# A transfer of 127 partitions made as one of 112 and one of 15

**Profiler page.** How to read it: one execution, slowest core, us unless ns; L and a number is a source line. 1 busy time by engine, 2 the same in 40 slices (tenths; PEclk the granted TensorE clock), 3 DMA queues, 4 the chain that set the end, 5 groups by cost and what they waited for, 6 DMA issues and landing times.

```text
span 1656.6 us, 27068 instructions
## 1 busy us (share of the span) xinstructions
PE 1517.1 (92%) x9146; PEld 956.9 (58%) x9146; DVE 945.2 (57%) x2599; ACT 842.7 (51%) x2040; POOL 444.3 (27%) x316
## 2 busy tenths in 40 slices
PE   6899999864999992999998988999999999999988
PEld 5566667653666661465665555565656565655654
DVE  5488878962111112556557687575756566667541
ACT  3687877631222221466665655556465646464632
POOL 5203030632000004400001443333424334343200
PEclk9999999986999996999999999999999999999999
DMA  4896000424111121340000100000000000000000
GB/s 105 284 348 227 1 1 14 151 81 187 49 45 47 46 83 59 99 140 14 14 1 14 52 4 4 4 4 4 4 4 9 10 4 17 4 30 4 29 14 19
DMA packets 73593, 92.40 MB, mean 56 GB/s; under 512 B 6350, under 2 KB 64788, under 8 KB 73460
## 3 DMA queue, kind: packets, MB, share of 16 engines
q1 hardware_dynamic: 67748, 75.07, 13.6%
q0 software_dynamic: 5712, 15.61, 3.1%
HBM read 39.68 MB, written 48.89 MB: 53 GB/s over the span
## 4 chain that ended last, share of the span: by engine, by line
PE 43%; DVE 10%; issue 4%; ACT 3%; POOL 1%; DMA 0%; ACTq 0%; DVEq 0%; POOLq 0%
PE pair L2007 9%; PE pair L1975 6%; PE pair L1891 5%; PE pair L1922 5%; PE pair L1902 4%; PE pair L1990 3%; PE pair L1942 3%; PE pair L2015 3%; DVE local_prob L1511 2%; DVE xn L1569 2%; ACT local_prob L1685 2%; PE pair L1984 1%; PE pair L1948 1%; DVE sb_w L1528 1%; DVE local_prob L1490 1%
## 5 line engine op out<-in xcount | busy, mean ns | idle before, releaser
L641 DVE TENSOR_TENSOR_SCAN sb_prod<-big,scan_floor 128x128 f32<-128x128 f32 (+3 forms) x256 | 208.5, 879 | 32.3 <-ACT big L717 16.0
L1694 ACT ACTIVATE local_probT<-pair 128x512 f32<-128x512 f32 x192 | 111.4, 593 | 208.8 <-PE pair L1902 207.8
L1685 ACT ACTIVATE local_prob<-local_prob,local_neg_max 128x256 f32<-128x256 f32 (+3 forms) x384 | 190.3, 500 | 22.5 <-DVE local_neg_max L1490 22.1
L1398 POOL TENSOR_TENSOR local_rnorm<-local_norm_sq,half 128x16 f32<-128x16 f32 x32 | 93.2, 2912 | 382.1 <-DVE local_norm_sq L1542 382.1
L2007 PE MATMUL pair<-local_probT,big 128*128 128x512 f32 (+1 forms) x352 | 159.6, 603 | 3.2 <-ACT local_probT L1772 3.2
L1074 PE MATMUL pair<-big,moe_x_inT 128*128 x312 | 149.2, 602 | 0.6 <-ACT moe_x_inT L1039 0.6
L1902 PEld LDWEIGHTS pair<-ident,local_prob 128*128 128x128 f32 x768 | 86.4, 142 | 70.1 <-issue 54.1
L1902 PE MATMUL pair<-ident,local_prob 128*128 128x128 f32 x768 | 118.5, 281 | 4.4 <-DVE local_prob L1506 2.5
L1511 DVE TENSOR_TENSOR local_prob<-local_prob,local_inv 128x512 f32<-128x512 f32 (+1 forms) x128 | 119.0, 930 | 4.4
L1019 DVE TENSOR_TENSOR moe_hidden<-pair,moe_act_gate 128x512 f32<-128x512 f32 x39 | 27.0, 692 | 162.0 <-PE pair L1074 162.0
L717 ACT ACTIVATE big<-pair 128x128 f32<-128x128 f32 (+3 forms) x256 | 98.4, 446 | 33.0 <-PE pair L801 31.5
(11 more groups left out here) (235 smaller groups left out, 2802.8 us busy)
## 6 DMA issues: line engine op xcount, KB each, us to landing
moe_in<-sb_zero SPq DMA_DIRECT2D x1, 17280.0 KB, 53.0
moe_out<-sb_zero SPq DMA_DIRECT2D x1, 17280.0 KB, 103.3
big<-w SPq DMA_DIRECT2D x8, 1024.0 KB, 12.0
moe_x_in<-moe_in SPq DMA_DIRECT2D x39, 128.0 KB, 2.0
moe_out<-moe_y_out POOLq DMA_DIRECT2D x39, 128.0 KB, 2.0
big<-w SPq DMA_DIRECT2D x8, 512.0 KB, 7.5
big<-wqkv SPq DMA_DIRECT2D x2, 1536.0 KB, 6.8
big<-w SPq DMA_DIRECT2D x4, 640.0 KB
```

What stands on the lines that cost most here:

```text
L641: dve.tensor_tensor_scan(prod[s % 2][:, qd, 0:w][:, ::-1], keep[s % 2][:, qd, 0:w][:, ::-1], scan_floor[:, N - w:N][:, ::-1], 0.0, ALU.mul ...
L1685: last = act.activation(own, own, ACT.Exp, bias=neg_max[:, a % 2, hd:hd + 1], scale=-1.0, accum_out=sums[:, a % 2, hd:hd + 1])
L1694: act.activation(probT[:, k, :], RING[SLOT["t", no] % 3], ACT.Copy).then_inc(turned_sb, 1)
```

**Old kernel.**

| what | value |
|---|---|
| median of three runs | 1655.83 us (1654.2 to 1658.17) |
| the profiled execution | 1658.19 us, span in the trace 1656.6 us |
| PE busy | 1517.1 us, 92% |
| DVE, ACT, POOL busy | 945.2, 842.7, 444.3 us |
| DMA, 16 transfers local_prob<-h | 127.0 KB each |
| DMA, 8 transfers out<-h | 256.0 KB each, 2.4 us from issue to landing |
| DMA, 4 transfers local_prob<-moe_in | 512.0 KB each, 4.3 us from issue to landing |
| share of PE L2007, L2015 in the chain that ended last | 9%, 3% |

**Reference program.**

```python
def shift_token(t):                       # the right half of each token comes from the token before it
    t1, t2 = jnp.split(t, 2, axis=-1)
    t2 = jnp.pad(t2, ((0, 0), (1, 0), (0, 0)))[:, :-1]
    return jnp.concatenate([t1, t2], axis=-1)

h = embed(x)
h = h + stick_breaking_attention(_layernorm(h))
h = h + mixture_of_experts(_layernorm(h))      # 8 experts, top 2
h = h + causal_attention(_layernorm(h))        # rms norm, gates
y = _layernorm(h)
for l in range(2):                             # the local layers
    x = y
    qkv = shift_token(x) @ wqkv[l]             # 8 heads, width 64
    # l2norm, scales, rotary positions, attention in a window of 128 keys
    x = x + local_attention(q, k, v) @ wo[l]
    g = shift_token(x)
    mu, var = g.mean(-1), g.var(-1)
    g = (g - mu) / jnp.sqrt(var + 1e-05) * ln_g[l] + ln_b[l]
    a, b = jnp.split(g @ w1[l] + b1[l], 2, axis=-1)
    y = x + (a * jax.nn.gelu(b, approximate=False)) @ w2[l] + b2[l]
out = h + y
```

**Modification.** The transfer of 127 partitions becomes two, of partitions 0 to 111 and 112 to 126 of the source. The semaphore that VectorE waits for gets 48 per half of a job in place of 32. The bytes moved are the same.

```diff
+    SHIFT_ROWS = [(0, P - 16), (P - 16, P - 1)]
+
...
                     if j >= 1:
                         sp.wait_ge(normed, 4 * (2 * (j - 1) + u + 1))
-                    sp.dma_start(shifted[1:P, t0:t0 + T // 2, :],
-                                 h[0:P - 1, b * T + t0:b * T + t0 + T // 2, P:2 * P]).then_inc(shift_done[u], 16)
+                    for p0, p1 in SHIFT_ROWS:
+                        sp.dma_start(shifted[p0 + 1:p1 + 1, t0:t0 + T // 2, :],
+                                     h[p0:p1, b * T + t0:b * T + t0 + T // 2, P:2 * P]).then_inc(shift_done[u], 16)
                     sp.dma_start(shifted[0:1, t1:t0 + T // 2, :],
                                  h[P - 1:P, b * T + t1 - 1:b * T + t0 + T // 2 - 1, P:2 * P]).then_inc(shift_done[u], 16)
...
                 def shifted_half(j, u):
...
-                    dve.wait_ge(shift_done[u], 32 * (j + 1))
+                    dve.wait_ge(shift_done[u], 48 * (j + 1))
```

**Predicted.** TensorE, almost without gaps in the local layers, was taken as the bound, with one exposed transfer wait at the end. Gains of 4.9 us (wait) and 1.5 us (clock) sum to 6.4 us: 1649.5 us, range 1646.5 to 1653.5.

**Outcome.** Change in run time: -0.29%.

The changed kernel took 1653.99 us in the median of 17 runs (1641.89 to 1655.86); the kernel before, run beside it 17 times, took 1657.3 us (1649.45 to 1662.53). The ratio is 0.9971 with a 95% interval of 0.9959 to 0.9983: 4.8 us of 1655.83, somewhere between 2.8 and 6.8. The kernel before scatters by 13 us from run to run and the changed one by 14, so most of what follows is read from one short stretch of the traces, which differs by 3 us at most between traces of the same instructions.

A forecast was written before the change was run, and what follows sets the result against it.

The forecast's parts named there:

- Only the last transfer of 16 is waited for: Local layers: VectorE waited once, 5.7 us, for the last half of the last job; nobody waits for the 15 earlier transfers.
- 127 rows sit on one engine and 112 spread: Moved halves: 127 rows use one DMA engine of 16, at 21 GB/s; 112 rows spread over all.
- The strongest other side, a hold paid per row whatever the engines: At the tail a third issue only adds its 0.7 us, giving 1656.5 us; no separate chance given.
- TensorE resumes 4.9 us sooner: After the last transfer, TensorE resumes near 1612.3 instead of 1617.2, a gain of 4.9 us.
- A gap of 1.8 us probably spares most of that: Last job: a shorter TensorE gap avoids most of the half-clock cost on about 4.5 us of matmuls; counted as 1.5 us.
- 6.4 had been summed: Total gain forecast: 4.9 us from TensorE resuming sooner plus 1.5 us from clock.
- The ceiling set for it, 2.3 us: Most that the shorter TensorE gap in the last job could gain in clock: 2.3 us.

**Why the prediction was right in its direction, and the term that it had wrong.**

The main cause of the measured 4.8 us (ratio 0.9971, 0.9959 to 0.9983) is one wait in the last job. A transfer of 127 partitions ran on one DMA engine of 16 and reached VectorE 8.88 us after its issue; made as 112 and 15 it takes 3.35 us. The last stretch runs from VectorE's last addition of attention output, which releases the last transfers, to its last addition of all. With filler matmuls in both kernels, and TensorE's granted clock at 1.00 in both, it fell from 46.24 to 41.24 us, 5.00 us for the transfer alone.

- **Only the last transfer of 16 is waited for: right.** The prediction took it from a single wait of VectorE of 5.7 us in the local layers. With only the last transfer split, the kernel took 0.996 of before (0.9943 to 0.9977); with all but the last split, 1.0 (0.9986 to 1.0015).
- **127 rows sit on one engine and 112 spread: right.** It was read from a DMA share of 0.07 at 21 GB/s while the transfer ran. With the cut at 113 and 14 rows in place of 112 and 15, the wait was back at 5.20 us, the share at 0.07 and the time at 1.0003 of before. The Trainium skill, DMA: Bandwidth & Descriptors, section Why a DMA increments its semaphore by 16 and not by 1, says that the engines used are the largest number up to 16 that divides the slowest dimension of both sides, and gives 127 partitions as a case of one engine; by that rule 113 takes one as well and 112 takes 16. The traces agree, with 0.07 for 127 and for 113, and 0.58 at 146 GB/s in the half microsecond after the change in which the 112 and 15 partitions moved and the store behind them had not been issued.
- **The strongest other side, a hold paid per row whatever the engines: refuted.** All 254 rows still move in the changed kernel; the three issues take 1.60 and 0.67 us, where the second issue alone was held for 4.71 us before.
- **TensorE resumes 4.9 us sooner: right.** It was 5.06 us, from 12.41 to 7.35 us after the last attention addition. It is this close in part by luck. The prediction had TensorE resume at 1612.3, 7.1 us after the issue at 1605.22: 4.0 us to the statistics and 3.1 us from there to the first transpose. Measured were 3.35 and 3.55 us, 6.9 us in all, so two misses nearly cancel. The second is longer because the transfer no longer sets the start alone: the statistics start at 1610.68, but the centering, next in VectorE's order, also stands behind an addition that waits for TensorE's matmuls until 1612.64. By that order a still faster transfer would bring nothing here; no run tried one.
- **"A gap of 1.8 us probably spares most of that", counted as 1.5 us gained: this is the term that failed.** In the trace of the change the gap was 1.63 us and the clock fell all the same, to 0.50 from about 1615.3 to 1622.2. The four transposes gained 0.46 us and the gate and up matmuls behind them lost 1.07 us (21.08 to 22.15), so the term was a loss of 0.6 us in that trace, and the stretch gained 4.45 us where 6.4 had been summed. In another trace with the same gaps, of the kernel with only the last transfer split, the clock stayed at 1.00, the same matmuls took 19.12 us and the stretch was 7.47 us shorter than before: there the term was a gain of 2.4 us. What is left of the idle time is enough for the clock to fall in one execution and not in another, so the term is not one number. The ceiling set for it, 2.3 us, was near: filling the long gap of the kernel before took 2.55 us off the stretch.
- **The time.** 1649.5 us was forecast, in a range of 1646.5 to 1653.5; 1655.83 us by the ratio is 1651.0. The plain medians of the larger set of runs are 1657.3 and 1653.99, as the kernel before came out 1.5 us higher there than in its first three runs; 1653.99 lies 0.5 us above the range. The interval of the gain, 2.8 to 6.8 us, still holds the 6.4 that was summed, so it is the traces and not the whole runs that show the term to be off.

The missing 2 us of that trace were sought by filling the gaps with matmuls that nobody reads. With 1.88 and 1.25 us of them the changed kernel ran at 1.00, its gate and up matmuls took 19.15 us and its last stretch 41.24 us, at a ratio of 0.9943 (0.9926 to 0.996). One trace without filling stayed at 1.00 too, so this one does not show by itself that the filling kept the clock up. The long gap is clearer: without filling the clock fell in all three traces that have it, and with filling it stayed at 1.00 in the one taken.

How often the clock falls behind the short gaps was not measured; without filling there is one trace with the fall and one without. Also open is what holds the issue of a transfer behind one that sits on one engine.

**What to carry to other kernels.**

Look at how many DMA engines a transfer keeps busy before asking how many bytes it has: where the share is 1/16 at some 20 GB/s, as for 127 or 113 partitions here, another cut is worth a try. A cut at 112, a multiple of 16, shortened the transfer; one a row further did not. It pays only where the transfer is waited for; here that was one of 16, in the drain at the end where no other job covers it. When a long gap of TensorE becomes a short one, do not book the clock as won: read the granted clock after the change, in more than one trace.

**What the runs showed of the hardware that was not expected.**

- Idle gaps of 1.63 and 1.20 us with 0.63 us of transposes between them brought the granted clock from 1.00 to 0.50 (of 2.4 GHz, so 1.2 GHz) in one trace, and left it at 1.00 in another with the same gaps. In the trace of before it was low from about 1613.2 to 1623.4, half of that idle time, and 4.0 us of gate matmuls ran in it; in the trace of after it was low from about 1615.3 to 1622.2, and 6.1 us of them did. So the shorter gap can have the longer stretch of slow matmuls; in two other traces with the long gap it was 5.7 and 5.2 us. The Trainium skill, TensorE: Matmul & The Clock Gate, section What's actually happening, says of the free-running window in which the gate judges activity that "it doesn't reset when your kernel starts"; an outcome that depends on where a gap falls in it would follow, and the two traces with equal gaps are in line with it (22.15 and 19.12 us for the same gate and up matmuls), though no run here moved a gap alone.
- A transfer on one engine holds the next issue of the same queue: 4.5 to 4.7 us behind 127 rows and 4.67 us for the issues of 113 and 14 rows together, against mostly 1.6 us for those of 112 and 15 together. It costs little here: in the changed kernel SyncE waits for VectorE ahead of these issues for 546 us in all.
- One float32 matmul of 512 columns took about 0.9 us with the clock up and stands in the trace as two records (4 of them as x8, 3.70 us), so four of them were more than twice too long for a gap of 1.63 us.
